# Output stores of the second stage issued by the sync engine, and the last output tile in two halves

**Profile.** How to read it: one execution, slowest core, us unless ns; L and a number is a source line. 1 busy time by engine, 2 the same in 40 slices (tenths; PEclk the granted TensorE clock), 3 DMA queues, 4 the chain that set the end, 5 groups by cost and what they waited for, 6 DMA issues and landing times.

```text
span 1822.3 us, 28260 instructions
## 1 busy us (share of the span) xinstructions
PE 1784.6 (98%) x8400; PEld 1482.9 (81%) x8400; DVE 1478.2 (81%) x2883; ACT 621.7 (34%) x755; POOL 144.5 (8%) x268
## 2 busy tenths in 40 slices
PE   5999999999999999999999999999999999999998
PEld 4888888887888888887888888888888888888886
DVE  5888887987788887986888887987888887996553
ACT  4333334224333333224333343224333333222330
POOL 4000000010000000010000000010000000001100
PEclk8999999999999999999999999999999999999999
DMA  7555543554555544554555444555444445545552
GB/s 229 182 164 160 166 140 126 171 168 128 186 163 164 154 136 146 157 168 147 165 163 173 150 129 154 161 159 164 137 144 141 140 124 158 159 148 195 184 190 81
DMA packets 157052, 285.79 MB, mean 157 GB/s; under 512 B 16898, under 2 KB 97938, under 8 KB 156482
## 3 DMA queue, kind: packets, MB, share of 16 engines
q1 hardware_dynamic: 143906, 248.56, 43.7%
q0 software_dynamic: 13088, 36.70, 7.2%
HBM read 264.16 MB, written 44.11 MB: 169 GB/s over the span
## 4 chain that ended last, share of the span: by engine, by line
PE 88%; DVE 5%; ACT 2%; issue 2%; DMA 2%; SPq 0%; DVEq 0%; ACTq 0%; POOLq 0%; POOL 0%
PE out_ps L972 10%; PE out_ps L974 10%; PE out_ps L973 10%; PE gate_ps L972 9%; PE up_ps L972 8%; PE gate_ps L974 8%; PE gate_ps L973 8%; PE up_ps L974 8%; PE up_ps L973 8%; PE gate_ps L1002 2%; PE up_ps L1002 2%; PE t_ps L1085 2%; DVE room L774 1%; PE t_ps L1012 1%; ACT w_hi L511 1%
## 5 line engine op out<-in xcount | busy, mean ns | idle before, releaser
L511 ACT ACTIVATE w_hi<-w_raw 128x1024 fp32r<-128x1024 f32 x320 | 347.1, 1087 | 480.2 <-PE gate_ps L1002 214.3
L676 DVE TENSOR_TENSOR w_lo<-w_raw,w_hi 128x1024 fp32r<-128x1024 f32 x308 | 382.5, 1244 | 98.6 <-ACT w_hi L511 88.8
L774 DVE COPY_PREDICATED room<-q_mask,code_ps 128x256 f32<-128x256 uint8 (+1 forms) x840 | 362.6, 480 | 2.9
L972 PE MATMUL gate_ps<-x_hi,w_hi 128*128 128x512 f32 x704 | 283.9, 403 | 13.1 <-DVE x_lo L683 12.5
L974 PE MATMUL gate_ps<-x_hi,w_lo 128*128 128x512 f32 x704 | 277.8, 395 | 0.0
L973 PE MATMUL gate_ps<-x_lo,w_hi 128*128 128x512 f32 x704 | 276.4, 393 | 0.0
L768 DVE TENSOR_SCALAR q_mask<-room,thr 128x256 uint8<-128x256 f32 (+1 forms) x840 | 272.2, 365 | 0.7
L972 PE MATMUL up_ps<-x_hi,w_hi 128*128 128x512 f32 x672 | 268.3, 399 | 0.0
L972 PE MATMUL out_ps<-act_hi,w_hi 128*128 128x512 f32 x672 | 264.6, 394 | 0.2 <-DVE w_lo L676 0.2
L974 PE MATMUL up_ps<-x_hi,w_lo 128*128 128x512 f32 x672 | 262.7, 391 | 0.0
L974 PE MATMUL out_ps<-act_hi,w_lo 128*128 128x512 f32 x672 | 262.0, 390 | 0.0
(11 more groups left out here) (128 smaller groups left out, 2105.9 us busy)
## 6 DMA issues: line engine op xcount, KB each, us to landing
w_raw<-w_in SPq DMA_DIRECT2D x268, 512.0 KB, 3.5
b_raw<-bgu_gathered SPq DMA_DIRECT2D x264, 128.0 KB, 2.5
w_raw<-weff_scratch SPq DMA_DIRECT2D x32, 512.0 KB, 4.2
bgu_gathered<-bgu_in SPq DMA_DIRECT2D x32, 352.0 KB
x_scratch<-x POOLq DMA_DIRECT2D x32, 256.0 KB, 2.6
out<-x POOLq DMA_DIRECT2D x32, 256.0 KB, 2.5
ad_gathered<-ad_in SPq DMA_DIRECT2D x32, 192.0 KB
w_raw<-ad_gathered SPq DMA_DIRECT2D x12, 512.0 KB, 3.4
```

Of the source, the lines that this page charges most:

```text
L511: return nc.scalar.activation(dst, src, ACT.Copy)
L676: done = nc.vector.tensor_tensor(by_tile(w_lo, c % SLOTS), raw_by_tile(c, last), f32(by_tile(w_hi, c % SLOTS)), ALU.subtract)
L774: add(lambda: nc.vector.copy_predicated(target, q_mask[:, 2 * (i % 3) + chain, 0:width], code_of.to_broadcast([P, width])), after=0, befor ...
L972: mm(out_ap, w_hi_ap, m_hi, start=start, stop=False)
```

**Timings so far.**

| what | value |
|---|---|
| median of three runs | 1824.71 us |
| the profiled execution, its time | 1823.87 us |
| the profiled execution, its span | 1822.3 us |
| TensorE busy, share of the span | 1784.6 us, 98% |
| VectorE busy | 1478.2 us, 81% |
| ScalarE busy | 621.7 us, 34% |
| GpSimd busy | 144.5 us, 8% |
| TensorE busy between 1720 and 1760 us (second stage) | 40.00 us |
| TensorE's granted clock in that stretch | 1.00 |
| mean of the DMA engines' busy share in that stretch | 0.60 |
| output stores (256 KB, 32 of them), median from issue to landing | 2.5 us |
| loads of w_eff units (512 KB, 32 of them), median from issue to landing | 4.2 us |

**Computes.**

```python
def _L1_cond_ref(x, weight, scale_log, codebook, lora_A, lora_B):
    O, I = weight.shape
    lora_delta = lora_B @ lora_A * (LORA_ALPHA / LORA_RANK)
    ...
    w_q = (w * scale).reshape(O, I)
    w_eff = w_q + lora_delta
    return x @ w_eff.T

x = x + _L0_cond_ref(x, ...)      # gated FFN with adapters
x = x + _L1_cond_ref(x, L1_cond_weight, L1_cond_scale_log, ...)
```

**Modification.** The sync engine issues the output stores of the second stage, each behind the evacuation that it waits for and ahead of a weight load; GpSimd has no work left in that stage. Each x1 buffer has its own count of landed stores, on which VectorE waits directly. The last tile of the last block is computed as two halves of 256 tokens, in two PSUM banks, with an evacuation and a store for each.

```diff
...
 FT = NT + 1
 FC = 3
 HT = H // P
+HALF_TG = TG // 2
 UNIT = KT * P
 
 
...
         t_hi_placed, t_lo_placed = sem("t_hi_placed"), sem("t_lo_placed")
         xsum_done = sem("xsum_done")
         x1_stored, x1_free = sem("x1_stored"), sem("x1_free")
+        out_stored = [sem("out_stored0"), sem("out_stored1")]
+        out_rest_stored = sem("out_rest_stored")
         unit_done, x_used, delta_done = sem("unit_done"), sem("x_used"), sem("delta_done")
         q_step, weff_stored, piece_stored = sem("q_step"), sem("weff_stored"), sem("piece_stored")
         setup_step, idx_ready, scale_ready = sem("setup_step"), sem("idx_ready"), sem("scale_ready")
...
             def second(g, last):
 
                 half = NG * (U_FFN // 2) + g * (HT // 2)
-                for c in range(SLOTS, HT if last else HT + SLOTS):
+
+                def store(o, cols=slice(0, TG), extra=0, stored=None):
+                    wait(evac_done, (NG + g) * HT + (o + 1 + BUFFERS + extra))
+                    sp.dma_start(out[bass.ds(g, 1), o, :, cols].rearrange("a p n -> (a p) n"),
+                                 x1[:, o % 2, cols]).then_inc(stored or out_stored[o % 2], 16)
+
+                def load(c):
                     if c < HT:
                         wait_w_eff(c)
                     load_unit(c, half, w_eff(c % HT))
-                    if c == 5 and not last:
-
-                        wait(x1_stored, (g + 2) * (16 * HT))
-                        wait(weff_stored, 16 * NQ)
-                        wait(x_split, (g + NG + 1) * KT)
-                        sp.dma_start(x_staged, x1_d[bass.ds(g + 1, 1), :, :, :].rearrange("a p k n -> (a p) k n")).then_inc(x1_loaded, 16)
+
+                load(SLOTS)
+                load(SLOTS + 1)
+                if not last:
+
+                    wait(x1_stored, (g + 2) * (16 * HT))
+                    wait(weff_stored, 16 * NQ)
+                    wait(x_split, (g + NG + 1) * KT)
+                    sp.dma_start(x_staged, x1_d[bass.ds(g + 1, 1), :, :, :].rearrange("a p k n -> (a p) k n")).then_inc(x1_loaded, 16)
+                for o in range(HT):
+                    if last and o == HT - 1:
+                        store(o, slice(0, HALF_TG))
+                        store(o, slice(HALF_TG, TG), 1, out_rest_stored)
+                    else:
+                        store(o)
+                    c = SLOTS + 2 + o
+                    if c < (HT if last else HT + SLOTS):
+                        load(c)
 
             with loop(sp, NG - 1) as g:
                 ffn(g, False)
             ffn(NG - 1, True)
+            for credited in out_stored:
+                sp.sem_inc(credited, 16)
             with loop(sp, NG - 1) as g:
                 second(g, False)
             second(NG - 1, True)
+            for stored in out_stored:
+                wait(stored, 16 * (NG * HT // 2 + 1))
+            wait(out_rest_stored, 16)
 
         @block.gpsimd
         def _(pool):
...
                         store_x1(g * HT + j, j, x1_d[bass.ds(g, 1), :, j, :].rearrange("a p n -> (a p) n"))
                     finish(g, last, i)
 
-            def second(g):
-                for o in range(HT):
-                    store_x1(NG * HT + g * HT + o, o, out[bass.ds(g, 1), o, :, :].rearrange("a p n -> (a p) n"))
-
 
             wait(x_split, KT)
             load_piece(0, 0)
...
             with loop(pool, NG - 1) as g:
                 ffn(g, False)
             ffn(NG - 1, True)
-            with loop(pool, NG) as g:
-                second(g)
-
-            wait(x1_stored, 16 * 2 * NG * HT)
 
         @block.scalar
         def _(act):
...
                 nc.vector.tensor_tensor(act_lo[:, at, :], gated[:, k % 2:k % 2 + 1, :], f32(act_hi[:, at, :]),
                                         ALU.subtract).then_inc(act_split, 1)
 
-            def residual(n, j, at):
-
-
-                dve.wait_ge(x1_free, n + 1)
+            def sum_x(j, at):
+
                 nc.vector.tensor_tensor(x1[:, j % 2:j % 2 + 1, :], f32(x_hi[:, at, :]), f32(x_lo[:, at, :]),
                                         ALU.add).then_inc(xsum_done, 1)
 
-            def evacuate(n, j):
+            def residual(n, j, at):
+                dve.wait_ge(x1_free, n + 1)
+                sum_x(j, at)
+
+            def evacuate(n, j, cols=slice(0, TG), of=None):
                 dve.wait_ge(xsum_done, n + 1)
-                nc.vector.tensor_tensor(x1[:, j % 2, :], x1[:, j % 2, :], out_ps[j % 2][:, :],
+                nc.vector.tensor_tensor(x1[:, j % 2, cols], x1[:, j % 2, cols], (of or out_ps[j % 2])[:, cols],
                                         ALU.add).then_inc(evac_done, 1)
 
 
...
                     if v == HT - 1 and not last:
                         for k in range(KT - 1):
                             split_x(m + k, k, slice(k, k + 1), staged=True)
-                    residual(n, v, slice(v, v + 1))
+                    dve.wait_ge(x1_free, NG * HT + BUFFERS)
+                    dve.wait_ge(out_stored[v % 2], 16 * (g * (HT // 2) + (v // 2 + 1)))
+                    sum_x(v, slice(v, v + 1))
                     dve.wait_ge(unit_done, base + (v + 1))
-                    evacuate(n, v)
+                    if v == HT - 1 and last:
+                        evacuate(n, v, slice(0, HALF_TG))
+                        dve.wait_ge(unit_done, base + (v + 2))
+                        evacuate(n, v, slice(HALF_TG, TG), gate_ps[0])
+                    else:
+                        evacuate(n, v)
                     if v == HT - 1 and not last:
                         split_x(m + v, v, slice(v, v + 1), staged=True)
                     if v < HT - SLOTS or not last:
...
                         if k == 1:
                             delta(g * NPIECE + it + 5, PIECES[5][1], 2 * g + 2)
 
-            def second(g):
+            def second(g, last):
 
                 base = NG * U_FFN + g * HT
                 for o in range(HT):
...
                         if k < KT - 1:
                             last.then_inc(x_used, 1)
 
-                    unit(o % SLOTS, out_ps[o % 2][:, :], x_moving, stop=True, wait=wait if o == 0 else None,
-                         mark=mark if o == HT - 1 else None).then_inc(unit_done, 1)
+                    if last and o == HT - 1:
+                        for h in range(2):
+                            cols = slice(h * HALF_TG, (h + 1) * HALF_TG)
+                            unit(o % SLOTS, (out_ps[o % 2], gate_ps[0])[h][:, cols], lambda k: (x_hi[:, k, cols], x_lo[:, k, cols]),
+                                 stop=True).then_inc(unit_done, 1)
+                    else:
+                        unit(o % SLOTS, out_ps[o % 2][:, :], x_moving, stop=True, wait=wait if o == 0 else None,
+                             mark=mark if o == HT - 1 else None).then_inc(unit_done, 1)
 
             with loop(pe, NG) as g:
                 ffn(g)
-            with loop(pe, NG) as g:
-                second(g)
+            with loop(pe, NG - 1) as g:
+                second(g, False)
+            second(NG - 1, True)
 
 
 def kernel(**inputs):
```

More of the change, by code:

```diff
@@ L865, in split_act @@
                                         ALU.subtract).then_inc(act_split, 1)
+            def sum_x(j, at):
+                nc.vector.tensor_tensor(x1[:, j % 2:j % 2 + 1, :], f32(x_hi[:, at, :]), f32(x_lo[:, at, :]),
+                                        ALU.add).then_inc(xsum_done, 1)
             def residual(n, j, at):
                 dve.wait_ge(x1_free, n + 1)
-                nc.vector.tensor_tensor(x1[:, j % 2:j % 2 + 1, :], f32(x_hi[:, at, :]), f32(x_lo[:, at, :]),
-                                        ALU.add).then_inc(xsum_done, 1)
-            def evacuate(n, j):
+                sum_x(j, at)
+            def evacuate(n, j, cols=slice(0, TG), of=None):
                 dve.wait_ge(xsum_done, n + 1)
-                nc.vector.tensor_tensor(x1[:, j % 2, :], x1[:, j % 2, :], out_ps[j % 2][:, :],
+                nc.vector.tensor_tensor(x1[:, j % 2, cols], x1[:, j % 2, cols], (of or out_ps[j % 2])[:, cols],
                                         ALU.add).then_inc(evac_done, 1)
```

**Outcome.** New time over old: 0.9974, so close to no change.

| | before | after |
|---|---|---|
| time, median | 1824.71 us (9 runs) | 1819.34 us (9 runs) |
| ratio, 95% interval | | 0.9974 (0.9965 to 0.9984), or -6.4 to -2.9 us |
| the profiled execution, its time | 1823.87 us | 1818.21 us |
| its span | 1822.3 us | 1816.6 us |
| start of the last evacuation | 1814.29 us | 1814.12 us |

The kernel became 0.26% faster.

A forecast was written before the change was run, and what follows sets the result against it. TensorE was taken to bound the second stage, so the change could act only at the end (-2 us) and in the first token block (+1 us): -1 us, giving 1823.6 us, range 1820.8 to 1826.0.

The forecast's parts named there:

- the end: End of the program, after the last matmuls: halved tile, shorter evacuation and sync-engine store together save about 2 us.
- GpSimd's own closing work: At the program's end: perhaps 1 us more saved if GpSimd's closing now lies far ahead of the end.
- The rest of the end: Last store, from the sync engine without GpSimd's wake-up and descriptor work, 128 KB instead of 256 KB: 1.0 to 1.5 us less.
- The two halves: Last tile: 48 matmuls instead of 24 cost 0.3 us more, the half-size last evacuation about 0.3 us less.
- The stall in the first token block: Second stage, first block: tile 0's store stands behind the 2 MB reload, so TensorE stalls about 1 us.
- The late side: First block: tile 0's store lands near 1661.5 us; residual and evacuation, 0.69 us each, end near 1663.
- The early side: First block: TensorE wants the bank at 1661.9 us, by tile ends 5.44 us apart counted back from 1694.61.

**Why the prediction was wrong.**

**The forecast was right in direction and right about where the change acts, and missed because it gave the end too little.** It summed -2 us at the end and +1 us in the first token block of the second stage to -1 us and 1823.6 us, with a range from 1820.8 us up; measured were 1819.34 against 1824.71 us, a ratio of 0.9974 (0.9965 to 0.9984).

**The main cause.** GpSimd issued the last store, so it was the last engine to arrive at the program's end, and its closing DRAIN (an instruction that each engine runs just ahead of the end, where all engines wait for one another) of 3.75 us stood behind that store's landing. Since the change, GpSimd drains (8.00 us) under the second stage's matmuls, and the sync engine's DRAIN takes 0.013 us. The stretch from the end of the last evacuation to the end of the span went from 7.28 to 2.06 us: 4.0 us are the DRAIN and the steps around it, 1.2 us the shorter path of the store. Two runs show it from both sides. With only the last of the 32 stores moved to the sync engine the kernel took 1819.35 us, ratio 0.9970 (0.9960 to 0.9979), and the stretch was 2.8 us long. With GpSimd made to wait for the last landing in the changed kernel, without moving a DMA, it took 1829.92 us, ratio 1.0028 (1.0019 to 1.0038), and the stretch was 10.07 us, 8.00 of them the DRAIN.

**The step that failed** is the term for GpSimd's own closing work, put at "perhaps 1 us more"; it measured 4.0 us. The profile before had the size: the last store is issued at 1815.67, stores of this kind land in 2.3 to 2.5 us, which makes 1818, and the span ends at 1822.3. The 4 us after the landing belonged to something that the change would take off the path.

**The rest of the end was sized well.** The store without GpSimd's issue and with half the bytes was put at 1.0 to 1.5 us less and is 1.24 us less. In these traces the first bytes move about 1.1 us after GpSimd begins the issue (1815.67 to about 1816.8) and about 0.8 us after the sync engine does (1814.61 to about 1815.4). The Trainium skill, "DMA: Bandwidth & Descriptors", section "Latency and other measured facts", states about 1 us for a DMA generated by GpSimd and about 0.6 us for one from the sync engine; the trace agrees for GpSimd and shows 0.2 us more for the sync engine. The two halves were put at +0.3 us of matmuls and -0.3 us of evacuation and measured +0.31 and -0.27 us. With the last tile whole again and all stores on the sync engine, the stretch from the start of the evacuation of the tile before the last to the end took 8.50 us instead of 8.23 us: the halves are worth 0.3 us, half the bytes of the last store being the third part of that trade.

**The stall in the first token block was foreseen, and is larger than forecast.** The forecast had the first tile's store land behind the 2 MB reload of the next block's input, and TensorE wait about 1 us for a bank. It waits 2.16 us, against 0.31 us before, so the change lost 1.85 us there. In the profiles of three more kernels with the same order of stores it is 1.7 to 1.9 us. With 31 of the 32 stores left on GpSimd it is 0.5 us, so it comes from moving the stores into the sync engine's queue. The late side was forecast well: the first stage ended 2.18 us earlier in the changed kernel's profile, and with that added the store lands at 1661.8 us and the evacuation ends at 1663.2 us, where 1661.5 and 1663 were forecast. The early side was not: the forecast had TensorE want the bank at 1661.9 us, and it wanted it at about 1661.1. The forecast counted tiles of 5.44 us back from an evacuation at 1694.61 us; that starts 0.2 us behind the first matmul of the tile after it (1694.41), and the count passed over a stall that was there already (0.31 us, over at 1667.05). The Trainium skill, "DMA: Bandwidth & Descriptors", section "Queues, rings and completion order", says that each DMA engine takes a queue's descriptors in ring order and alternates between queues; the trace agrees, as the first tile's store took 6.7 us to land beside the reload in its own queue and 8.8 us behind it in the same one. But order within the queue is not the whole story: with that store issued ahead of the reload, VectorE no longer waited for it, yet TensorE stood 2.26 us one tile later, because the next weight unit was now the one to come late (ScalarE waited 8.16 us for it, against 7.12 us in the changed kernel). The DMA engines are full there (a busy share of 1.03 from 1652 to 1661 us of the changed kernel), and what is put ahead makes something else late.

**The sum.** -5.22 (evacuation to end), -0.27 (shorter evacuation), +0.31 (halves on TensorE) and +1.85 us (stall) make -3.3 us, within the measured -6.4 to -2.9 us. The two profiled spans differ by 5.7 us; another 2.2 us lie in the first stage, which the change does not touch and whose last evacuation starts at 1641.07 before and 1638.89 after. 1.8 of these are TensorE's clock: before, it was at 1.2 GHz from 855.1 to 858.5 us, with 9 matmuls in that stretch, and in the profile of the changed kernel it stayed at 2.4 GHz, with 17. In both, TensorE had been idle for 2.8 us shortly ahead, so why it fell in one alone is not shown. Over the seven profiled kernels the time at 1.2 GHz in the first stage goes from 13.7 us (in the changed kernel, whose first stage is the shortest) to 23.9 us, and the three with 23.9 us end that stage latest, at 1642.9 to 1644.1 us. This is the spread of executions and is not credited to the change. The timed runs carry it too: of the nine of the changed kernel the two shortest (1818.21 and 1818.78 us) have a mean granted clock of 0.996 and the two longest (1822.32 and 1822.35 us) one of 0.994. The medians differ by 5.4 us; whether any of the 2 us beyond the sum is due to the change stays open.

**What to carry to other kernels.**

Ask of each engine when it passes its last wait, not only which ends the chain of waits: an engine with a long way out, as GpSimd has here (3.75 to 8.00 us), is better let go early, and the last store given to one with a short way out (the sync engine, 0.013 us). In a profile this is the gap between the last landing and the end of the span, and the instructions that are not counted as busy have to be read for it. Moving transfers into the queue of a large load made them as late as that load here (8.8 us both). Move only those that lie on the path: the one last store, moved alone, gave as much as the whole change (1819.35 against 1819.34 us). And before a difference of 2 us between two profiles is explained, compare the granted clock of the stretches that the change does not touch.

**What the runs showed of the hardware that was not expected.**

- GpSimd's closing DRAIN took 7.998 us in five kernels, to the nanosecond, whether it stood behind the first stage or at the end, and there whether GpSimd had slept for 170 us or passed 32 waits before it, and 3.75 and 3.81 us in the two kernels in which it had issued 32 and 31 output stores. The sync engine's took 0.013 us in the six kernels in which it issued the last store, and 0.384 us in the kernel before. Why more stores issued by GpSimd go with a shorter DRAIN was not found.
- With the last tile in halves, matmuls of 256 columns start 0.120 us apart against 0.227 us for 512 columns, so a tile made of twice as many matmuls costs 0.31 us on top of 5.44 us.
- TensorE's granted clock can fall to 1.2 GHz in one execution and not in the next of the same code: after 2.8 us idle it fell at 855.1 us in one profile (9 matmuls in 3.4 us) and stayed at 2.4 GHz in another (17). After a stall of about 2 us in the second stage it fell in one of five profiled kernels, at a price of about 1.6 us.
